# One engine instead of two for centring the chunks between the layers

### What is the reference?

```python
x = x + 0.5 * ffn(layernorm(x), W_base, b_base, W_router, A, B)
x = x + attn(layernorm(x), Wq, Wk, Wv, Wo)
x = x + 0.5 * ffn(layernorm(x), W_base, b_base, W_router, A, B)
```

### Which lines change?

GpSimdE's part of the centring, the pairs with n % 4 == 3, goes to VectorE, which now centres all 48 and all 32 in the order of n. VectorE reads the mean from PSUM, where GpSimdE had read a copy of it in SBUF. Two semaphores (`c1p`, `c2p`) go, and whoever waited on them waits on VectorE's (`c1v`, `c2v`). GpSimdE keeps the stores and the sums, and further on its share of the rotation of the queries. The diff, cut:

```diff
-    c1 = lambda n: "c1p" if n % 4 == 3 else "c1v"
...
-    c2 = lambda n: "c2p" if n % 4 == 3 else "c2v"
...
             if earlier:
-                sy.wait_ge(*at(c1(earlier[-1]), earlier[-1]))
+                sy.wait_ge(*at("c1v", earlier[-1]))
...
             if n >= 20:
-                sy.wait_ge(*at(c2(n - 8), n - 8))
+                sy.wait_ge(*at("c2v", n - 8))
...
-        def center1(first, count):
-            for n in range(first, first + count):
-                if n % 4 == 3:
-                    t, c = x1_seq[n]
-                    q.wait_ge(*at("rg%d" % x1_slot[n], n))
-                    q.wait_ge(*at("meanback", ("f1", t)))
-                    q.wait_ge(*at("mk", ("f1", 31, t)))
-                    q.tensor_tensor(xc[t][:, c:c + 2, :], resh(ring4[x1_slot[n]], (2, 512)),
-                                    f1["acc1"][:, tk(t)].unsqueeze(1).broadcast_to([128, 2, 512]),
-                                    ALU.subtract).then_inc(*up("c1p", n))
-
         store("f1", 29, 2, False)
         store("f1", 30, 2, False)
         store("f1", 31, 2, False)
-        center1(0, 2)
         store("f1", 29, 0, False)
-        center1(2, 5)
         store("f1", 30, 0, False)
-        center1(7, 5)
         store("f1", 31, 0, False)
-        center1(12, 4)
         store("f1", 29, 1, False)
-        center1(16, 5)
         store("f1", 30, 1, False)
-        center1(21, 5)
         store("f1", 31, 1, False)
-        center1(26, 22)
 
 
...
-        def center2(first, count):
-            for n in range(first, first + count):
-                if n % 4 == 3:
-                    t, c = x2_seq[n]
-                    q.wait_ge(*at("ry%d" % x2_slot[n], n))
-                    q.wait_ge(*at("meanback", ("wo", t)))
-                    if n >= 8:
-                        q.wait_ge(*at("c2v", 2))
-                        q.wait_ge(*at("c2p", 3))
-                    if n >= 16:
-                        q.wait_ge(*at("c2v", 10))
-                        q.wait_ge(*at("c2p", 11))
-                    q.tensor_tensor(xc3[t][:, c:c + 2, :], resh(x2s[x2_slot[n]], (2, 512)),
-                                    f2["acc1"][:, tk(t)].unsqueeze(1).broadcast_to([128, 2, 512]),
-                                    ALU.subtract).then_inc(*up("c2p", n))
-
         store("wo", 29, 0, False)
         store("wo", 30, 0, False)
         store("wo", 31, 0, False)
-        center2(0, 3)
         store("wo", 29, 1, False)
-        center2(3, 5)
         store("wo", 30, 1, False)
-        center2(8, 5)
         store("wo", 31, 1, False)
-        center2(13, 19)
...
         def center1(first, count):
             for n in range(first, first + count):
-                if n % 4 != 3:
-                    t, c = x1_seq[n]
-                    v.wait_ge(*at("rg%d" % x1_slot[n], n))
-                    if n % 16 == 0:
-                        v.wait_ge(*at("meanback", ("f1", t)))
-                        v.wait_ge(*at("mk", ("f1", 31, t)))
-                    v.tensor_tensor(xc[t][:, c:c + 2, :], resh(ring4[x1_slot[n]], (2, 512)),
-                                    bank(MB[t][0]).unsqueeze(1).broadcast_to([128, 2, 512]),
-                                    ALU.subtract).then_inc(*up("c1v", n))
+                t, c = x1_seq[n]
+                v.wait_ge(*at("rg%d" % x1_slot[n], n))
+                if n % 16 == 0:
+                    v.wait_ge(*at("meanback", ("f1", t)))
+                    v.wait_ge(*at("mk", ("f1", 31, t)))
+                v.tensor_tensor(xc[t][:, c:c + 2, :], resh(ring4[x1_slot[n]], (2, 512)),
+                                bank(MB[t][0]).unsqueeze(1).broadcast_to([128, 2, 512]),
+                                ALU.subtract).then_inc(*up("c1v", n))
 
...
         def center2(first, count):
             for n in range(first, first + count):
-                if n % 4 != 3:
-                    t, c = x2_seq[n]
-                    v.wait_ge(*at("ry%d" % x2_slot[n], n))
-                    if n % 16 == 0:
-                        v.wait_ge(*at("meanback", ("wo", t)))
-                    if n == 8:
-                        v.wait_ge(*at("c2p", 3))
-                    if n == 16:
-                        v.wait_ge(*at("c2p", 11))
-                    v.tensor_tensor(xc3[t][:, c:c + 2, :], resh(x2s[x2_slot[n]], (2, 512)),
-                                    bank(MB2[t][0]).unsqueeze(1).broadcast_to([128, 2, 512]),
-                                    ALU.subtract).then_inc(*up("c2v", n))
+                t, c = x2_seq[n]
+                v.wait_ge(*at("ry%d" % x2_slot[n], n))
+                if n % 16 == 0:
+                    v.wait_ge(*at("meanback", ("wo", t)))
+                if n == 8:
+                    v.wait_ge(*at("c2v", 3))
+                if n == 16:
+                    v.wait_ge(*at("c2v", 11))
+                v.tensor_tensor(xc3[t][:, c:c + 2, :], resh(x2s[x2_slot[n]], (2, 512)),
+                                bank(MB2[t][0]).unsqueeze(1).broadcast_to([128, 2, 512]),
+                                ALU.subtract).then_inc(*up("c2v", n))
 
...
-                pe.wait_ge(*at("c1p", 31))
+                pe.wait_ge(*at("c1v", 31))
...
-                    pe.wait_ge(*at(c2(n), n))
+                    pe.wait_ge(*at("c2v", n))
```

More of the change, by code:

```diff
@@ L195, in program @@
              "sq", "meanback", "varback", "ln", "rs1", "tables", "kvhalf", "krope", "vmul", "vdone",
-             "mkv", "mvt", "c1v", "c1p", "mq", "rope", "qshift", "qmul", "qadd", "msc", "sig", "mav", "comb", "mtr", "ocopy",
-             "c2v", "c2p"]
+             "mkv", "mvt", "c1v", "mq", "rope", "qshift", "qmul", "qadd", "msc", "sig", "mav", "comb", "mtr", "ocopy",
+             "c2v"]
     NAMES += ["stg%d" % k for k in range(2)] + ["xa%d" % k for k in range(6)] + ["xb%d" % k for k in range(6)]
@@ L905, in ocopy @@
                     a.wait_ge(*at("st%d" % (n % 4), n))
-                a.wait_ge(*at("c1p", 47))
+                a.wait_ge(*at("c1v", 47))
             a.activation(OT[:, u % 2, u // 2, :], bankh(7)[:, 0:512], ACT.Copy).then_inc(*up("ocopy", u))
@@ L1174, in keys @@
                 v.wait_ge(*at("c1v", 30))
-                v.wait_ge(*at("c1p", 31))
+                v.wait_ge(*at("c1v", 31))
             rotate(bank(kv_bank[t][0]), tab[t], f1["tmp"][0], f1["tmp"][1]).then_inc(*up("kvhalf", (t, 0)))
@@ L1492, in stat11 @@
             if c == 18:
-                pe.wait_ge(*at("c1v", 14))
+                pe.wait_ge(*at("c1v", 15))
                 pe.wait_ge(*at("varback", ("f1", 2)))
@@ L1527, in keyval @@
                     n = x1_of[(t, c)]
-                    pe.wait_ge(*at(c1(n), n))
+                    pe.wait_ge(*at("c1v", n))
                 weights(k, c)
@@ L1697, in run @@
                     n = x2_of[(t, c + 1)]
-                    pe.wait_ge(*at(c2(n), n))
-            pe.wait_ge(*at(c2(16 * t), 16 * t))
+                    pe.wait_ge(*at("c2v", n))
+            pe.wait_ge(*at("c2v", 16 * t))
             return run
```

### What does the profiler show before the change?

How to read it: one execution, slowest core, us unless ns; L and a number is a source line. 1 busy time by engine, 2 the same in 40 slices (tenths; PEclk the granted TensorE clock), 3 DMA queues, 4 the chain that set the end, 5 groups by cost and what they waited for, 6 DMA issues and landing times.

```text
span 2511.2 us, 37828 instructions; the slowest of 8 cores (2492.4 to 2511.2 us)
## 1 busy us (share of the span) xinstructions
PE 2377.1 (95%) x12752; PEld 1181.2 (47%) x12994; DVE 764.8 (30%) x1940; ACT 1033.1 (41%) x1193; POOL 698.0 (28%) x668
## 2 busy tenths in 40 slices
PE   3899999999999669999999999999999889999999
PEld 2554444444444225555555555444444354444444
DVE  7640110111103335555555555100000142222112
ACT  4443222222222227777777777343333232322221
POOL 0043444444442212222222222444444130000000
PEclk8789999999999879999999999999999999999999
DMA  9736554555565843333333333686666786666663
GB/s 294 262 131 211 171 171 168 176 176 173 192 226 184 265 162 104 116 102 112 108 102 118 102 107 134 218 288 236 237 219 233 268 272 211 235 218 230 212 234 104
DMA packets 115756, 469.86 MB, mean 187 GB/s; under 512 B 13680, under 2 KB 13936, under 8 KB 78192
## 3 DMA queue, kind: packets, MB, share of 16 engines
q1 hardware_dynamic: 96928, 408.46, 49.0%
q0 software_dynamic: 17920, 58.73, 5.9%
q10 hardware_dynamic: 720, 0.23, 0.0%
HBM read 408.65 MB, written 58.72 MB: 186 GB/s over the span
## 4 chain that ended last, share of the span: by engine, by line
PE 87%; DMA 5%; DVE 2%; ACT 2%; issue 2%; another core or an unknown queue 1%; DVEq 1%; SPq 0%; POOL 0%; ACTq 0%; POOLq 0%
PE PS L1391 57%; PE PS L1575 17%; PE PS L1611 4%; PE PS L1594 3%; PE PS L1363 2%; PE PS L1403 1%; DMA arena<-wo 1%; ACT arena L739 1%; DMA arena<-sinx 1%; DMA arena<-wv 1%; DMA arena<-wb 1%; ACT arena L755 1%; PE PS L1336 1%; PE PS L1655 1%
## 5 line engine op out<-in xcount | busy, mean ns | idle before, releaser
L1391 PE MATMUL PS<-arena 128*128 128x512 bf16 x6958 | 1576.1, 383 | 20.2 <-ACT arena L755 3.7
L1391 PEld LDWEIGHTS PS<-arena 128*128 128x128 bf16 x7104 | 698.7, 99 | 862.0 <-issue 71.9
L739 ACT ACTIVATE arena<-arena 128x2048 bf16<-128x2048 f32 (+1 forms) x268 | 449.5, 1696 | 457.5 <-PE PS L1391 183.1
L1575 PE MATMUL PS<-arena 128*128 128x512 bf16 x1983 | 535.8, 380 | 4.6 <-issue 0.2
L782 ACT ACTIVATE arena<-arena 128x512 f32<-128x512 f32 x145 | 90.5, 628 | 606.6 <-DVE arena L1080 408.3
L1575 PEld LDWEIGHTS PS<-arena 128*128 128x128 bf16 x2048 | 193.2, 98 | 164.9 <-issue 3.5
L1080 DVE SCALAR_TENSOR_TENSOR arena<-PS,arena 128x512 f32<-128x512 f32 x96 | 71.7, 750 | 553.1 <-PE PS L1403 540.4
L913 ACT ACTIVATE arena<-PS 128x512 bf16<-128x512 f32 x384 | 227.7, 597 | 25.3 <-PE PS L1594 2.0
L678 POOL TENSOR_TENSOR arena<-arena 128x512 f32<-128x512 f32 x64 | 81.5, 1274 | 462.1 <-ACT arena L922 462.1
L638 POOL TENSOR_TENSOR arena<-arena 128x512 f32<-128x512 f32 x145 | 184.2, 1270 | 56.4 <-ACT arena L782 56.4
L636 POOL TENSOR_TENSOR arena<-arena 128x512 f32<-128x512 f32 x145 | 185.4, 1278 | 3.1
(11 more groups left out here) (126 smaller groups left out, 1330.5 us busy)
## 6 DMA issues: line engine op xcount, KB each, us to landing
arena<-wb SPq DMA_DIRECT2D x128, 1024.0 KB, 8.0
arena<-wq SPq DMA_DIRECT2D x64, 1024.0 KB, 5.2
arena<-wo SPq DMA_DIRECT2D x64, 1024.0 KB, 7.0
arena<-xp SPq DMA_DIRECT2D x24, 1024.0 KB, 12.5
arena<-xr SPq DMA_DIRECT2D x96, 256.0 KB, 3.0
x1h<-arena POOLq DMA_DIRECT2D x96, 256.0 KB, 3.4
arena<-x1h SPq DMA_DIRECT2D x48, 512.0 KB, 7.6
arena<-x1h SPq DMA_DIRECT2D x64, 256.0 KB, 4.0
```

The costliest lines, as they stand in the source:

```text
L739: a.activation(dst[:, 16 - n:16, :], src[:, 16 - n:16, :], ACT.Copy).then_inc(*up("cast", m))
L1391: mm = pe.matmul(b, w[:, c, :], xct[:, c, :], start=(c == 0), stop=(stop and c == NC - 1))
L1575: mm = pe.matmul(bank(u % 2), w[:, c, :], xc[hf][:, c, :], start=(c == 0), stop=(c == NC - 1))
```

### What were the times without the change?

| | |
|---|---|
| median time of the kernel | 2508.72 us |
| time of the profiled execution | 2512.78 us |
| its span, slowest core | 2511.2 us |
| TensorE (PE) busy | 2377.1 us, 95% |
| ScalarE (ACT) busy | 1033.1 us, 41% |
| VectorE (DVE) busy | 764.8 us, 30% |
| GpSimdE (POOL) busy | 698.0 us, 28% |

### What was predicted before the run?

TensorE, busy for 95% of the span, was taken as the bound, so only the two boundaries could change. Losses of 5.7 + 2.2, about 8 us, on 2508.72 us, rounded up for small waits, gave 2518 us, range 2507 to 2533.

### Faster or slower?

Run time went up by 0.85%.

The kernel after took 2528.72 us in the median, against 2508.26 us for the kernel before beside it: a ratio of 1.0085, interval 1.0065 to 1.0106. In two later measurements, on two different chips, the same two kernels came out at 0.9985 (0.9973 to 0.9997) and 1.0002 (0.9981 to 1.0023). The comparisons leave out executions in which all four cores of a die were over 1% longer than those of the other die at a lower TensorE clock; the others are called undisturbed here.

What follows compares the result with a forecast made beforehand.

Steps and rivals of the forecast that it cites:

- the 8 us of loss that were added up: Both boundaries: 5.7 us lost at the first plus 2.2 us at the second, about 8 us on 2508.72 us.
- The evacuation behind pair 15 starts 2.7 us later: First boundary: VectorE waits for chunk 15 before the evacuation done at 809.23, which moves to about 811.9, by 2.7 us.
- ScalarE's casts and the next weight loads hang on it: First boundary: casts and weight loads follow the delayed evacuation, so about 2.7 us is lost.
- The first boundary loses 5.7 us in all: First boundary: about 2.7 + 1.2 + 3 = 7 us lost, less 1.2 us for the quicker last centring.
- Three centrings become four, and pair 47 comes some 3 us later: First boundary near 899.20: a fourth centring costs 1.16 us; loads of chunks 43 and 47 wait, last chunk some 3 us later.
- VectorE's quicker centring: End of first boundary: the last chunk, arriving alone, gains 1.19 us, as centring costs 1.16 us on VectorE, 2.35 on GpSimdE.
- Thirteen in a row take 14.8 us: Second boundary, from 2050.75: nine VectorE centrings in a row taking 10.26 us become thirteen taking 14.8 us.
- They end 2.2 us later than GpSimdE's last did: Second boundary: VectorE's thirteen centrings end at 2065.6, where GpSimdE's last ended at 2063.3, so 2.2 us lost.
- The strongest way to be slower: First boundary: VectorE's order holds back every weight load, 23.8 us of waiting come three times, about 2560 us; slower-by-over-2% chance 0.04.

### Why was the prediction right in its number and wrong in its reason?

The prediction said 2518 us, between 2507 and 2533, slightly slower, because VectorE, in its fixed order, would hold back an evacuation, the last pairs of the first boundary and the end of the second. The measured 2528.72 us lies in the range, but by luck: without the cause that follows, the changed kernel takes 2507 to 2508 us in the median, no longer than the kernel before, and the 8 us of loss that were added up are not there.

**The main cause of the measured 20 us is a stretch of low TensorE clock on one pair of neighbouring cores; it comes with the unchanged kernel too, and measured again the change did not bring it.** In the profiled execution cores 6 and 7 were granted 0.81 of the clock for 159 us behind the first boundary, issued some 905 matmuls where a neighbour issued 1098, and lost 26 and 27 us there; the other six cores were as fast as before. Measured again on two chips, the changed kernel took 0.9985 (0.9973 to 0.9997) and 1.0002 (0.9981 to 1.0023) of the time before; with the first boundary's part of the change alone it took 2508.01 and 2507.05 us, with the second's alone 1.0008 (0.9975 to 1.0041) of the time before. The unchanged kernel took 2523.89 to 2530.66 us in three executions in which one pair was late, and its first trace has such a stretch on cores 4 and 5 from 57 to 217 us. For the two unprofiled executions of the first measurement only spans and mean clocks are on record (0.965 to 0.969 on the late pair, 0.976 to 0.984 on the others), so the stretch's place in them is argued, not seen.

Open: the late pair was over 20 us late in all three undisturbed executions of the first measurement, and in one of 19 of the same kernel later; the unchanged kernel had one over 15 us late in three of its 54 later ones. Why it was so frequent at first was not found. The first measurement's chip is not on record, and the kernel before, beside it there, took 2503.76 to 2508.72 us in its three: that the change brought the stretch on that chip is not excluded.

What became of the terms of the sum:

- *The evacuation behind pair 15 starts 2.7 us later.* Right: from 25.7 us after the first centring to 28.6 us on the mean of the eight cores. *ScalarE's casts and the next weight loads hang on it, so that the end comes 2.7 us later too.* This is the step that failed. The casts of the key weights did move, from 27.6 us after the first centring to 30.6, 31.3 and 30.9 us in three traces of the changed kernel; the very next casts, of the value weights, began at 45.0, 45.5 and 45.7 us, where three traces with the first boundary of the kernel before have 44.3, 44.6 and 46.6 us. With the evacuation put ahead of pair 15 again, the casts of the key weights began 3.0 us earlier and those of the value weights no earlier (46.2 us). Between the two, on the one core where the transfers were read, the DMA engines were some 92% taken by loads of pairs and weights for 46 us, and a load issued 2.6 us earlier landed at the same time. The prediction followed the waits from engine to engine and never looked at how full the transfers behind the last of them were; the page of the kernel before hides it, since its slices from 753 to 942 us show a DMA share of 0.5, 0.8 and 0.4.
- *The first boundary loses 5.7 us in all.* It lost nothing that can be seen. From the first centring to the start of the last product of keys and values the cores took 138.2, 139.2 and 143.0 us on average in three traces with the first boundary of the kernel before, and 137.5, 139.4, 140.5 and 140.4 us in four in which VectorE did all of its centring (142.7 us with the evacuation put back).
- *Three centrings become four, and pair 47 comes some 3 us later, less 1.2 us for VectorE's quicker centring.* Four in a row take 4.60 us, as forecast, but the last pair's centring ended 129.1, 129.8 and 133.8 us after the first one began in those three traces, and 128.2, 130.5, 131.2 and 131.6 us in the four others (133.3 us with the evacuation put back; means of eight cores): the 3 us are not to be seen. A part of them may have come back in a place that the prediction did not know, which no run takes by itself: in the kernel before VectorE waits 1.5 us for GpSimdE there (last section).
- *Thirteen in a row take 14.8 us.* They took 14.78 us. *They end 2.2 us later than GpSimdE's last did.* Mis-sized: from the first centring of the second boundary to the first evacuation behind it the cores took 65.1, 65.2 and 65.1 us on average in three traces with GpSimdE's part, and 66.0, 66.0, 66.1, 66.5 and 65.3 us in five without it, a loss of some 0.8 us (0.1 to 1.4 us). The 2.2 us were read on one core. On core 1 of the kernel before, remeasured, VectorE's row began at 2032.72 us and the pairs did not all come in time, so that GpSimdE's last ended at 2046.51, 13.8 us later; here VectorE alone needs 14.8 us, 1.0 us more:

```profile
2032.72 8.00 DVE L1281 TENSOR_TENSOR arena<-arena,PS 128x1024 bf16<-128x1024 f32 x7
2041.19 2.55 DVE L1281 TENSOR_TENSOR arena<-arena,PS 128x1024 bf16<-128x1024 f32 x2 [0.48 <-DMA arena<-x2h]
...
2044.17 2.34 POOL L705 TENSOR_TENSOR arena<-arena 128x1024 bf16<-128x1024 f32 x1 [5.46 <-DVE arena L1281]
```

Core 1 of the changed kernel, in its third measurement:

```profile
2034.52 14.78 DVE L1239 TENSOR_TENSOR arena<-arena,PS 128x1024 bf16<-128x1024 f32 x13
```

- *The strongest way to be slower: VectorE holds back every weight load and the 23.8 us of waiting come three times.* It did not happen; the wait of TensorE at the first boundary was 26.9 us with VectorE alone, and 28.1 us on core 3 of the kernel before (26.5 for VectorE and 1.6 for GpSimdE).

Without the late pair, the change moves the time by little or nothing: on one chip the changed kernel was 0.15% faster, with an interval that just leaves out zero, on the other it was no different. A loss of 8 us would be a ratio of 1.0032, which lies outside both intervals.

### What carries over to other kernels?

Before a difference of 1% on eight cores is explained by code, lay the spans of the cores side by side: a change of the program should show on all of them, and a loss that sits on two neighbours, in a stretch whose granted clock is below theirs elsewhere, calls for repeated measurement first, of the kernel before as well. And where engines hand on a delay through transfers, look at the DMA engines in just that stretch: here, with 92% of them taken, a load issued 2.6 us earlier landed no earlier, so that the delay ahead of it cost nothing.

### What did the runs show of the hardware?

**A third clock.** Beside full speed and one half (2.4 and 1.2 GHz), the records show stretches of 0.81 on two neighbouring cores: 159 us on cores 6 and 7 of the changed kernel from 924 us on; some 160 us on cores 4 and 5 of the kernel before from 57 us on, and as long on cores 2 and 3 of the changed kernel in its third measurement (both with short halves of the clock between); and, with the second boundary's part alone, one from 56 to 311 us on cores 6 and 7 (again with short halves) and one of the last 100 us, from 2409 us on, on cores 4 and 5. Before the stretch at 924 us TensorE had worked and waited in turn, with a mean clock of 0.78 from 870 to 924 us on core 6, and then began attention without a pause; core 5 had the same 0.78 there and went on at full speed. The Trainium skill, on the page "TensorE: Matmul & The Clock Gate", section "Seeing it yourself", tells of a peak-current limit that takes a whole die to 13/16 of its clock once three of its cores run dense matmuls, and holds it while the load lasts. The level agrees with the 0.81 here; the reach does not: in this trace all four cores of the die run products, only two of them fall while cores 4 and 5 stay at 1.00, and the stretch ends after 159 us with the same work going on. That this limit is what acts here, no run shows.

**VectorE waits for GpSimdE.** In the kernel before, core 3, a copy of 128x4 elements by VectorE and a centring by GpSimdE:

```profile
875.68 1.71 DVE L1195 COPY arena<-arena 128x4 bf16<-128x4 bf16 x1
...
875.02 2.34 POOL L652 TENSOR_TENSOR arena<-arena 128x1024 bf16<-128x1024 f32 x1 [5.54 <-DMA arena<-x1h]
```

The same copy in the kernel after, core 2, where GpSimdE has no centring:

```profile
879.84 0.17 DVE L1154 COPY arena<-arena 128x4 bf16<-128x4 bf16 x1
```

1.71 us for a copy that takes 0.17 us: it ends at 877.39 us, with GpSimdE's centring at 877.36. It was so with the first of the three such copies on 8 of 8 cores of the first profile of the kernel before (1.69 to 1.92 us), and on none of after (0.16 to 0.17 us). In the second profile of the kernel before it was so on 7 of 8; on the eighth, core 4, the copy began 7 ns ahead of the centring and took 0.17 us. VectorE's centring, whose second input lies in PSUM, shows no such thing (1.22 us beside GpSimdE or not). The Trainium skill, on the page "SBUF — State Buffer", section "Who interferes with whom", says that the two share a pair of ports that the first to start holds for its whole instruction, and names copies by VectorE among what can take it; the traces agree, the copy that began first included.
